# Moving the normalisations and the bf16 casts from ScalarE to GpSimd in a fused attention and feed-forward kernel

## The chip, the cores and the metric

The kernel runs on one core of a Trainium2 chip. The time is the device time of one execution in microseconds; three runs of the kernel before gave 701.38, 702.09 and 694.02 us, the median is 701.38. The engines are named as in the profile: PE (TensorE, matmul; PEld its weight load), DVE (VectorE), ACT (ScalarE), POOL (GpSimd), SP (SyncE, which here only issues DMAs).

## The reference

For x of shape 8 x 512 x 128 (batch, time, features), with a layer norm that has no gain and no bias:

```
ln(x)  = (x - mean) / sqrt(var + 1e-5)
x      = x + ln(attention(ln(x)))
x      = x + ln(ffn(ln(x)))
attention: q = x Wq;  latent = (x Wk + x Wv) Wdown;  k = latent Wup_k;  v = latent Wup_v
           16 heads of width 8; scores = q k^T / sqrt(128) * exp(-0.01 |t - t'|)
           softmax over the keys, times v, all heads side by side, times Wo
ffn:       silu(x Wgate) * (x Wup), then Wdown   (hidden width 384, weights int32 / 127)
```

## The kernel before

**Phases and slots.** A phase `p` is one pass over 32 slots (`SLOTS`). In it three batches are in work at once: batch `p` is in attention (`att`), batch `p + 2` gets its first norm, its q and k projections and their bf16 parts (`pre`), batch `p - 1` gets its output projection, the second norm, the feed-forward part and the last norm (`post`). The phases are -2 to 8. In phases 1 to 5 all three are in work; phase 0 has no `post`, phases 6 and 7 no `pre`, and phase 8 (the tail) only `post`.

**A slot of attention.** Slot `n` treats one pair of heads and one tile of 128 keys. PE computes the scores of slot `n + 1` (`scores`, lines 415, 420, 424), then adds to slot `n` the shift by the row maximum (`shift`, line 435) after DVE has multiplied the diagonal block (`fix`, line 729). ACT takes the exponential (line 603). `scores(n + 1)` waits for the exponential of slot `n - 1`, since the scores have two buffers. Every second slot PE multiplies two slots' probabilities with v (`weighted`, line 459). Behind that stands the slot's job, if it has one (lists `PRE`, `NEXT`, `ATT`, `POST`: "xT" at slot 6, "q" 8, "k" 10, "x1T" 13, "gate" 15, 16, 19, "up" 17, 21, 23, "down" 24 to 29), which all use the one PSUM bank `work`; then two row-maximum score blocks of the group ahead (`row_scores`, line 449), which DVE reduces (`maximum`, line 739).

**The maxima.** The heads are treated in four groups of eight slots. The maxima of group 1, 2, 3 and of the next batch's group 0 are turned by PE at slots 3.5, 11.5, 19.5 and 27.5 (line 507). DVE splits off a first bf16 part and a rest (lines 760, 762), POOL makes the second and third part (lines 867, 869, in its program at slots 4, 12, 20 and 28), SP writes them with six DMAs into the rows of `q_op` (`maxima_in`, line 307), two after each part. PE's `scores(8)`, `scores(16)` and `scores(24)`, issued in slots 7, 15 and 23, wait for all six (line 407).

**The parts of q and k.** ACT copies the projections to `qk` (line 618). For each half (0 is q, 1 is k) POOL multiplies them into `forms` (form, line 285), ACT casts `forms` to the first bf16 part (`first_part`, line 592), POOL subtracts it (rest, line 289), ACT casts the rest to the second part (`second_part`, line 597), POOL subtracts to the third part (third, line 292). SP then writes that half's parts to DRAM with six DMAs (`parts_out`, line 321). In phases -2 and -1 DVE does POOL's share of this (`SPLIT_STEPS_0`).

**A norm.** DVE computes sums and moments (lines 700, 718), the negated mean (`mean_off`, line 721) and the variance plus epsilon (line 722); POOL raises that to -1/2 (`inverse_root`, line 857) and multiplies `mean_off` with it (line 859); ACT applies scale and bias tile by tile, four tiles of 128 x 128 (`norm_apply`, line 583). The four norms are those of x (moments in slot 1, applied by ACT in slots 3 and 4), of the attention output y (6; 7 and 8), of x1 (10; 11 and 12) and of the feed-forward output (30; 31). In the tail DVE takes two of the four tiles (`norm_half`, line 708).

**Order.** Every engine works through its own program in order, and waits on semaphores. In ACT's program slot 11 is: the exponential, `first_part(0)` (which waits for POOL's form), two tiles of the norm of x1. In SP's program the order in a phase is: maxima 1, operand loads, x_res, maxima 2, operand loads, `parts_out(0)`, maxima 3, `parts_out(1)`, maxima 4. In POOL's program slot by slot: maxima, the silu products behind the gates (lines 875 and 877, one slot after each gate), steps of the split (`SPLIT_STEPS`), inverse roots (y at slot 6, x1 at 9, x at 1, the last at 30), and the residual adds (lines 888, 897).

Of the kernel before, what the change touches and what calls it, by code (L numbers as in the profile page):

```python
# [30 lines left out]
P = 128  # L31
# [29 lines left out]
SPLIT_STEPS = ((("form", 0), 10), (("form", 1), 12), (("rest", 0), 13), (("rest", 1), 14),  # L61
               (("third", 0), 18), (("third", 1), 19))
# [60 lines left out]
def sandwich(nc, x, w_q, w_k, w_v, w_o, w_dkv, w_uk, w_uv, w_gate, w_up, w_down, out):  # L123
    with ExitStack() as ctx:
# [47 lines left out]
        mean_off = [sb(f"mean_off{i}", [P, T]) for i in range(4)]  # L172
# [45 lines left out]
        scales_ready = [sem(f"scales_ready_{n}") for n in ("x", "y", "x1", "f")]  # L218
# [355 lines left out]
        def act_phase(act, p, par):  # L574
# [3 lines left out]
            def norm_apply(src, dst, which, b, half):  # L578

                if half == 0:  # L580
                    act.wait_ge(scales_ready[which], b + 1)
                for t in (2 * half, 2 * half + 1):
                    ins = nc.scalar.activation(dst[:, t, :], src[:, t, :], ACT.Identity,  # L583
                                               scale=rstd[which][:, t:t + 1], bias=mean_off[which][:, t:t + 1])
                ins.then_inc(normed[which], 1)

# [12 lines left out]
            for n in range(SLOTS):  # L599
# [41 lines left out]
                if pre:  # L641
                    if n == (11 if att else 9):
                        first_part(0)
                    elif n == (13 if att else 12):
                        first_part(1)
                    elif n == (14 if att else 11):
                        second_part(0)
                    elif n == (16 if att else 14):
                        second_part(1)
                    if n in (3, 4):  # L650
                        norm_apply(x_in, xn, 0, j, n - 3)
# [8 lines left out]
                if post:  # L660

                    if n in (7, 8) and not (ends(p) and n == 8):
                        norm_apply(yn, yn, 1, p - 1, n - 7)
                    elif n in (11, 12) and not (ends(p) and n == 12):
                        norm_apply(x1, x1n, 2, p - 1, n - 11)
                    elif n == 31:
                        norm_apply(yn, yn, 3, p - 1, 0)
                        if not ends(p):
                            norm_apply(yn, yn, 3, p - 1, 1)
# [23 lines left out]
        def dve_phase(dve, p, par):  # L693
# [10 lines left out]
            def norm_half(src, dst, which):  # L704

                dve.wait_ge(scales_ready[which], p)
                for t in (2, 3):
                    ins = nc.vector.tensor_scalar(dst[:, t, :], src[:, t, :], moments[which][:, t, 0:1],
                                                  rstd[which][:, t:t + 1], ALU.subtract, ALU.mult)
                ins.then_inc(normed[which], 1)  # L710
                dve.wait_ge(normed[which], 2 * p)

            def norm_moments(which, b):

                step, st, mo = ln_step[which], stats[which], moments[which]
                wait_alone(dve, "dve", step, 3 * b + 1)
                for t in range(T):
                    ins = nc.vector.bn_aggr(mo[:, t, :], st[:, t, :])
                ins.then_inc(step, 1)
                dve.wait_ge(step, 3 * b + 2)  # L720
                nc.vector.tensor_scalar(mean_off[which][:], mo[:, :, 0], -1.0, None, ALU.mult)
                nc.vector.tensor_scalar(rstd[which][:], mo[:, :, 1], EPS, None, ALU.add).then_inc(step, 1)  # L722
# [127 lines left out]
        def pool_phase(pool, p, par):  # L850
# [3 lines left out]
            def inverse_root(which, b):  # L854

                pool.wait_ge(ln_step[which], 3 * b + 3)
                nc.gpsimd.tensor_tensor(rstd[which][:], rstd[which][:], minus_half[:], ALU.pow).then_inc(root_ready[which], 1)  # L857
                pool.wait_ge(root_ready[which], b + 1)
                nc.gpsimd.tensor_tensor(mean_off[which][:], mean_off[which][:], rstd[which][:],  # L859
                                        ALU.mult).then_inc(scales_ready[which], 1)  # L860

            for n in range(SLOTS):
# [15 lines left out]
                if pre and att:  # L878
                    for step, slot in SPLIT_STEPS:
                        if slot == n:  # L880
                            split(pool, nc.gpsimd, j, *step)
                if post and n == 6:
                    inverse_root(1, p - 1)
                if post and n == 8 and not ends(p):
                    pool.wait_ge(xres_loaded, 16 * p)
                    pool.wait_ge(normed[1], 2 * p)
                    wait(pool, stored, 16 * (p - 1))
                    nc.gpsimd.tensor_tensor(x1[:], yn[:], x_res[:], ALU.add).then_inc(x1_ready, 1)
                if post and n == 9:
                    inverse_root(2, p - 1)  # L890
                if pre and n == 1:
                    inverse_root(0, j)
                if post and n == 30:
                    inverse_root(3, p - 1)
                if post and n == 31 and not ends(p):
# [47 lines left out]
```

## Time and profile before

| what | value |
|---|---|
| runs | 701.38, 702.09, 694.02 us |
| the profiled execution | 694.29 us, its span 692.6 us |
| mean granted TensorE clock | 0.913 |
| PE, DVE, ACT, POOL busy | 80%, 76%, 61%, 32% of the span |
| DMA | 59.39 MB, 86 GB/s |

The span runs from the first to the last instruction; 1.7 us of the execution lie around it. A group of the profile is a line of the kernel with one engine and operation: its busy time, the mean of one instruction, and the idle time of the engine just before. A pause on one engine matters where the chain that ends last goes through it. The granted clock is given as a share of the full 2.4 GHz.

### The profile page before, as it was taken

Reading aid. Unit: us, or ns where it says so; the run is one execution under the profiler, and the core shown is the slowest. Engines: PE = TensorE matmul, PEld = TensorE weight load, DVE = VectorE, ACT = ScalarE, POOL = GpSimd, SP = SyncE. Lnnn points to the kernel's source line nnn. Section 1 sums busy time; section 2 is a strip of 40 time slices with the busy share of each in tenths; the row PEclk is TensorE's granted clock in tenths of the full one; section 3 lists DMA queues with packets and bytes.
Section 4 is the critical chain, followed back from the end, with each engine's and each line's share of the span. In section 5 each row is a group of like instructions: output and inputs, shape, how many; then the busy total and the mean of one; then the engine's idle time right before and its main releaser. Section 6 shows DMA issues by size and latency. Waiting matters only on the chain.

```text
span 692.6 us, 13489 instructions
## 1 busy us (share of the span) xinstructions
PE 552.7 (80%) x4048; PEld 228.7 (33%) x4048; DVE 525.4 (76%) x1783; ACT 423.7 (61%) x590; POOL 222.7 (32%) x242
## 2 busy tenths in 40 slices
PE   3137887887998879987887878988998899889825
PEld 1111433242343324432343323442344234323322
DVE  1449887896879768887886767996788889887434
ACT  3240675577747685677655685676756675667722
POOL 4000153016703373216712274125702231223120
PEclk9995799999999999999998999997999899989957
DMA  3695525352225325442324325161324320000000
GB/s 79 208 185 171 131 57 155 90 124 48 93 94 124 62 49 185 89 99 49 111 91 111 62 47 185 51 137 33 105 96 111 62 48 3 19 16 2 18 15 15
DMA packets 55502, 59.39 MB, mean 86 GB/s; under 512 B 7753, under 2 KB 42697, under 8 KB 55433
## 3 DMA queue, kind: packets, MB, share of 16 engines
q1 hardware_dynamic: 54872, 56.69, 31.9%
q0 software_dynamic: 560, 1.84, 0.9%
q8 instruction: 36, 0.59, 0.4%
q14 instruction: 34, 0.27, 0.1%
HBM read 30.26 MB, written 27.26 MB: 83 GB/s over the span
## 4 chain that ended last, share of the span: by engine, by line
PE 44%; DVE 21%; POOL 8%; issue 8%; ACT 8%; SPq 7%; DMA 2%; DVEq 1%; ACTq 0%; POOLq 0%
PE o_acc L459 12%; DVE max_junk L739 9%; PE rowscore L449 9%; SPq L321 4%; PE work L484 3%; PE work L521 3%; DVE stats L700 3%; PE work L525 3%; SPq L307 3%; PE score L415 3%; ACT probs L603 2%; PE work L500 2%; POOL forms L285 2%; PE score L435 2%; DMA q_op<-neg_max 2%
## 5 line engine op out<-in xcount | busy, mean ns | idle before, releaser
L739 DVE CUSTOM_DVE_ANT_0 max_junk<-rowscore,fix_row 128x512 bf16<-128x512 f32 x512 | 336.1, 684 | 66.3 <-PE rowscore L449 62.4
L603 ACT ACTIVATE probs<-score 128x1024 f32<-128x1024 f32 x256 | 261.5, 1021 | 165.9 <-PE score L435 164.8
L449 PE MATMUL rowscore<-k_op,q_op 48*128 48x512 bf16 x512 | 156.0, 416 | 42.9 <-DVE row_max L739 40.3
L459 PE MATMUL o_acc<-probs,v_op 128*32 128x512 f32 x960 | 142.0, 666 | 0.0
L729 DVE TENSOR_TENSOR score<-score,fix_key 128x256 f32<-128x256 f32 x256 | 109.1, 426 | 16.1 <-PE score L424 16.0
L449 PEld LDWEIGHTS rowscore<-k_op,q_op 48*128 48x128 bf16 x512 | 38.6, 94 | 208.9 <-DVE row_max L739 145.8
L857 POOL TENSOR_TENSOR rstd<-rstd,minus_half 128x4 f32<-128x4 f32 x32 | 32.6, 1017 | 170.8 <-DVE rstd L722 170.8
L415 PE MATMUL score<-q_op,k_op 51*128 51x256 bf16 (+2 forms) x384 | 63.3, 293 | 20.4 <-ACT probs L603 9.7
L435 PE MATMUL score<-q_op,shift_rows 51*128 51x128 bf16 x512 | 64.7, 228 | 8.5 <-DVE score L729 8.5
L420 PE MATMUL score<-q_op,k_op 51*128 51x256 bf16 (+2 forms) x384 | 62.3, 281 | 11.6 <-ACT probs L603 11.4
L867 POOL CAST neg_max<-max_rest 16x128 bf16<-16x128 f32 x32 | 9.0, 280 | 190.8 <-DVE max_rest L762 190.8
L424 PE MATMUL score<-q_op,k_op 48*128 48x128 bf16 x512 | 69.5, 227 | 0.0
L521 PE MATMUL work<-x1n_t,wffn 128*128 128x512 f32 x84 | 48.0, 653 | 1.0
L739 DVE DVE_READ_ACCUMULATOR2_ANT row_max<- 128x1 f32 x512 | 42.0, 82 | 0.0
L435 PEld LDWEIGHTS score<-q_op,shift_rows 51*128 51x128 bf16 x512 | 29.8, 100 | 27.3 <-DVE score L729 20.0
L875 POOL TENSOR_TENSOR th<-th,gates 128x512 f32<-128x512 f32 x21 | 26.6, 1267 | 27.9 <-ACT th L636 27.5
L424 PEld LDWEIGHTS score<-q_op,k_op 48*128 48x128 bf16 x512 | 32.7, 99 | 7.1 <-issue 2.0
L415 PEld LDWEIGHTS score<-q_op,k_op 51*128 51x128 bf16 x384 | 19.8, 96 | 35.9 <-ACT probs L603 16.0
L285 POOL TENSOR_TENSOR forms<-qk,grow 128x1024 f32<-128x1024 f32 x12 | 28.2, 2348 | 8.9 <-ACT qk L618 8.9
L420 PEld LDWEIGHTS score<-q_op,k_op 51*128 51x128 bf16 x384 | 21.2, 98 | 24.5 <-ACT probs L603 15.8
L583 ACT ACTIVATE yn<-yn,mean_off,rstd 128x128 f32<-128x128 f32 x60 | 25.4, 484 | 5.4 <-POOL mean_off L859 5.4
L877 POOL TENSOR_TENSOR th<-th,gates 128x512 f32<-128x512 f32 x21 | 26.7, 1274 | 1.6
(118 smaller groups left out, 643.2 us busy)
## 6 DMA issues: line engine op xcount, KB each, us to landing
qk_rows<-parts SPq DMA_DIRECT2D x32, 384.0 KB, 3.2
q_op<-qk_rows SPq DMA_DIRECT2D x64, 192.0 KB, 3.9
k_op<-qk_rows SPq DMA_DIRECT2D x64, 192.0 KB, 4.8
qk_rows<-parts SPq DMA_DIRECT2D x32, 256.0 KB, 3.3
qk_rows<-parts SPq DMA_DIRECT2D x32, 128.0 KB, 3.1
q_op<-neg_max SPq DMA_DIRECT2D x192, 4.0 KB
x_in<-L_attn_x SPq DMA_DIRECT2D x8, 256.0 KB, 2.8
x_res<-L_attn_x SPq DMA_DIRECT2D x8, 256.0 KB, 4.8
```

The source lines that it names most:

```text
L285: ops.tensor_tensor(forms[:, f, :], qk[:, half:half + 1, :].broadcast_to([P, 2, S]), grow[:], ALU.mult).then_inc(form_ready, 1)
L415: pe.matmul(score[:, n % 2, e, after], k_op[par][rows, KEY_A, h, keys], q_op[par][rows, FORM_A, h, after], start=True, stop=True, skip_gro ...
L420: pe.matmul(score[:, n % 2, e, before], k_op[par][rows, KEY_B, h, keys], q_op[par][rows, FORM_B, h, before], start=True, stop=True, skip_g ...
L424: mm = pe.matmul(score[:, n % 2, e, keys], k_op[par][rows, KEY_A, h, keys], q_op[par][rows, FORM_A, h, keys], start=True, stop=False, skip ...
L435: mm = pe.matmul(score[:, n % 2, e, keys], shift_rows[rows, :], q_op[par][rows, FORM_A, 2 * g + pair, keys], start=False, stop=True, skip_ ...
L449: pe.matmul(rowscore[:, e, :], q_op[batch][rows, FORM_A, h, P * qt:P * qt + P], k_op[batch][rows, KEY_A, h, :], start=True, stop=True).the ...
L459: mm = pe.matmul(o_acc[32 * i:32 * i + 32, :], v_op[par][:, kt, g * HG + i, :], probs[:, (n + i // 2) % 4, i % 2, :], start=kt == 0, stop= ...
L521: mm = pe.matmul(ffn_bank(p, kind, i), wffn[:, 0 if kind == "gate" else 1, i, :], x1n_t[:], start=True, stop=True)
L603: nc.scalar.activation(probs[:, n % 4], score[:, n % 2], ACT.Exp, scale=SCORE_SCALE).then_inc(exp_done, 1)
L729: nc.vector.tensor_tensor(block_, block_, fix_key[:, None, :].broadcast_to([P, 2, P]), ALU.mult).then_inc(fixed, 1)
L739: nc.vector.tensor_tensor_reduce(out=max_junk[:, e, :], in0=rowscore[:, e, :], in1=fix_row[:, first:first + S], scale=1.0, scalar=-3.0e38, ...
L857: nc.gpsimd.tensor_tensor(rstd[which][:], rstd[which][:], minus_half[:], ALU.pow).then_inc(root_ready[which], 1)
```

## The change

The four norms are applied by POOL directly behind its inverse root, as (x - mean) * rstd with DVE's moments, four tiles at a time (two in the tail, where DVE keeps its two). `mean_off` and the semaphores `scales_ready` go, with DVE's line 721 and POOL's line 859. In phases 0 to 5 the four casts to the first and second part go from ACT to POOL as steps of `SPLIT_STEPS`, and that list gets new slots. In phases -2 and -1 ACT keeps the casts.

```diff
--- before.py
+++ after.py
@@ -58,8 +58,8 @@
         (19, "gate", 2), (21, "up", 1), (23, "up", 2),
         (24, "down", 0), (25, "down", 1), (27, "down", 2), (29, "down", 3))
 
-SPLIT_STEPS = ((("form", 0), 10), (("form", 1), 12), (("rest", 0), 13), (("rest", 1), 14),
-               (("third", 0), 18), (("third", 1), 19))
+SPLIT_STEPS = ((("form", 0), 10), (("cast", 0, 0), 11), (("rest", 0), 12), (("form", 1), 13), (("cast", 0, 1), 14),
+               (("third", 0), 15), (("cast", 1, 0), 17), (("rest", 1), 18), (("cast", 1, 1), 19), (("third", 1), 21))
 SPLIT_STEPS_0 = ((("form", 0), 9), (("rest", 0), 11), (("form", 1), 12), (("third", 0), 13),
                  (("rest", 1), 14), (("third", 1), 16))
 LEAD = 12
@@ -169,7 +169,6 @@
         stats = [sb(f"stats{i}", [P, T, 6]) for i in range(4)]
         moments = [sb(f"moments{i}", [P, T, 2]) for i in range(4)]
         rstd = [sb(f"rstd{i}", [P, T]) for i in range(4)]
-        mean_off = [sb(f"mean_off{i}", [P, T]) for i in range(4)]
 
 
         ident = sb("ident", [P, P])
@@ -215,7 +214,6 @@
         form_ready, part1_ready, rest1_ready = sem("form_ready"), sem("part1_ready"), sem("rest1_ready")
         part2_ready, part3_ready = sem("part2_ready"), sem("part3_ready")
         root_ready = [sem(f"root_ready_{n}") for n in ("x", "y", "x1", "f")]
-        scales_ready = [sem(f"scales_ready_{n}") for n in ("x", "y", "x1", "f")]
         normed = [sem(f"normed_{n}") for n in ("x", "y", "x1", "f")]
         tanh_ready, product_ready, silu_ready = sem("tanh_ready"), sem("product_ready"), sem("silu_ready")
         ln_step = [sem(f"ln_step_{n}") for n in ("x", "y", "x1", "f")]
@@ -575,15 +573,6 @@
             pre, load, att, post = runs(p)
             j, nxt = p + 2, 1 - par
 
-            def norm_apply(src, dst, which, b, half):
-
-                if half == 0:
-                    act.wait_ge(scales_ready[which], b + 1)
-                for t in (2 * half, 2 * half + 1):
-                    ins = nc.scalar.activation(dst[:, t, :], src[:, t, :], ACT.Identity,
-                                               scale=rstd[which][:, t:t + 1], bias=mean_off[which][:, t:t + 1])
-                ins.then_inc(normed[which], 1)
-
             def first_part(half):
 
                 f = slice(2 * half, 2 * half + 2)
@@ -638,17 +627,15 @@
                         if i == 0:
                             act.wait_ge(x1_ready, p)
                         nc.scalar.copy(yn[:, i, :], ffn_bank(p, kind, i)).then_inc(job_read, 1)
-                if pre:
-                    if n == (11 if att else 9):
+                if pre and not att:
+                    if n == 9:
                         first_part(0)
-                    elif n == (13 if att else 12):
+                    elif n == 12:
                         first_part(1)
-                    elif n == (14 if att else 11):
+                    elif n == 11:
                         second_part(0)
-                    elif n == (16 if att else 14):
+                    elif n == 14:
                         second_part(1)
-                    if n in (3, 4):
-                        norm_apply(x_in, xn, 0, j, n - 3)
                 if isinstance(p, int) and p == -1 and n == 15:
                     act.wait_ge(distances_cut, 2)
                     nc.scalar.activation(fix_row[:], fix_row[:], ACT.Exp, scale=2 * DECAY)
@@ -657,16 +644,6 @@
                         act.wait_ge(turned, m + 1)
                         src = score[:, 1, m, 0:HID] if m < 2 else o_acc[:, 0:HID]
                         nc.scalar.copy(wffn[:, m], src.rearrange("p (j q) -> p j q", j=J)).then_inc(turned_copied, 1)
-                if post:
-
-                    if n in (7, 8) and not (ends(p) and n == 8):
-                        norm_apply(yn, yn, 1, p - 1, n - 7)
-                    elif n in (11, 12) and not (ends(p) and n == 12):
-                        norm_apply(x1, x1n, 2, p - 1, n - 11)
-                    elif n == 31:
-                        norm_apply(yn, yn, 3, p - 1, 0)
-                        if not ends(p):
-                            norm_apply(yn, yn, 3, p - 1, 1)
 
         @block.scalar
         def _(act):
@@ -703,7 +680,7 @@
 
             def norm_half(src, dst, which):
 
-                dve.wait_ge(scales_ready[which], p)
+                dve.wait_ge(root_ready[which], p)
                 for t in (2, 3):
                     ins = nc.vector.tensor_scalar(dst[:, t, :], src[:, t, :], moments[which][:, t, 0:1],
                                                   rstd[which][:, t:t + 1], ALU.subtract, ALU.mult)
@@ -718,7 +695,6 @@
                     ins = nc.vector.bn_aggr(mo[:, t, :], st[:, t, :])
                 ins.then_inc(step, 1)
                 dve.wait_ge(step, 3 * b + 2)
-                nc.vector.tensor_scalar(mean_off[which][:], mo[:, :, 0], -1.0, None, ALU.mult)
                 nc.vector.tensor_scalar(rstd[which][:], mo[:, :, 1], EPS, None, ALU.add).then_inc(step, 1)
 
             def fix(n):
@@ -855,9 +831,25 @@
 
                 pool.wait_ge(ln_step[which], 3 * b + 3)
                 nc.gpsimd.tensor_tensor(rstd[which][:], rstd[which][:], minus_half[:], ALU.pow).then_inc(root_ready[which], 1)
-                pool.wait_ge(root_ready[which], b + 1)
-                nc.gpsimd.tensor_tensor(mean_off[which][:], mean_off[which][:], rstd[which][:],
-                                        ALU.mult).then_inc(scales_ready[which], 1)
+                wait_alone(pool, "pool", root_ready[which], b + 1)
+
+            def norm_apply(src, dst, which, tiles=range(T)):
+
+                for t in tiles:
+                    ins = nc.gpsimd.tensor_scalar(dst[:, t, :], src[:, t, :], moments[which][:, t, 0:1],
+                                                  rstd[which][:, t:t + 1], ALU.subtract, ALU.mult)
+                    if t % 2:
+                        ins.then_inc(normed[which], 1)
+
+            def cast(half, part):
+
+                f = slice(2 * half, 2 * half + 2)
+                if part == 0:
+                    wait_alone(pool, "pool", spilled[half], 16 * DMAS_OUT * j)
+                    wait_alone(pool, "pool", form_ready, 2 * j + half + 1)
+                else:
+                    wait_alone(pool, "pool", rest1_ready, 2 * j + half + 1)
+                nc.gpsimd.tensor_copy(parts[:, part, f, :], forms[:, f, :]).then_inc((part1_ready, part2_ready)[part], 1)
 
             for n in range(SLOTS):
                 for kind, i in jobs_of(p, n - .5):
@@ -877,10 +869,15 @@
                         nc.gpsimd.tensor_tensor(th[:, i % 2], th[:, i % 2], gates[:, i % 2], ALU.add).then_inc(silu_ready, 1)
                 if pre and att:
                     for step, slot in SPLIT_STEPS:
-                        if slot == n:
+                        if slot != n:
+                            continue
+                        if step[0] == "cast":
+                            cast(*step[1:])
+                        else:
                             split(pool, nc.gpsimd, j, *step)
                 if post and n == 6:
                     inverse_root(1, p - 1)
+                    norm_apply(yn, yn, 1, range(2) if ends(p) else range(T))
                 if post and n == 8 and not ends(p):
                     pool.wait_ge(xres_loaded, 16 * p)
                     pool.wait_ge(normed[1], 2 * p)
@@ -888,10 +885,13 @@
                     nc.gpsimd.tensor_tensor(x1[:], yn[:], x_res[:], ALU.add).then_inc(x1_ready, 1)
                 if post and n == 9:
                     inverse_root(2, p - 1)
+                    norm_apply(x1, x1n, 2, range(2) if ends(p) else range(T))
                 if pre and n == 1:
                     inverse_root(0, j)
+                    norm_apply(x_in, xn, 0)
                 if post and n == 30:
                     inverse_root(3, p - 1)
+                    norm_apply(yn, yn, 3, range(2) if ends(p) else range(T))
                 if post and n == 31 and not ends(p):
                     pool.wait_ge(normed[3], 2 * p)
                     nc.gpsimd.tensor_tensor(x1[:], yn[:], x1[:], ALU.add).then_inc(out_ready, 1)
```

## Rows read from the trace of the kernel before

**Rows 1.** The page, first part: busy time (share of the span) and number of instructions.

```profile
PE 552.7 (80%) x4048; PEld 228.7 (33%) x4048; DVE 525.4 (76%) x1783; ACT 423.7 (61%) x590; POOL 222.7 (32%) x242
```

**Rows 2.** The page, the chain that ended last, by engine.

```profile
PE 44%; DVE 21%; POOL 8%; issue 8%; ACT 8%; SPq 7%; DMA 2%; DVEq 1%; ACTq 0%; POOLq 0%
```

**Rows 3.** Waits, whole span: engine and line, what it waited for, total us, times, longest.

```profile
ACT parts L592 <- POOL forms L285: 11.4, 6, 2.1
...
PE score L415 <- DMA q_op<-neg_max: 5.9, 7, 1.4
```

**Rows 4.** Timeline of ACT, phase 4: start us, duration us, ..., idle before and releaser.

```profile
397.33 1.02 ACT L603 ACTIVATE probs<-score 128x1024 f32<-128x1024 f32 x1 [0.54 <-PE score L435]
400.48 1.04 ACT L592 CAST parts<-forms 128x1024 bf16<-128x1024 f32 x1 [2.13 <-POOL forms L285]
401.44 0.87 ACT L583 ACTIVATE x_res<-x,mean_off,rstd 128x128 f32<-128x128 f32 x2
402.22 1.00 ACT L603 ACTIVATE probs<-score 128x1024 f32<-128x1024 f32 x1
```

**Rows 5.** Timeline of PE, phase 4, slots 12 to 24, and slot 0 of phase 5.

```profile
399.03 0.22 PE L435 MATMUL score<-q_op,shift_rows 51*128 51x128 bf16 x2
...
403.27 0.34 PE L420 MATMUL score<-q_op,k_op 51*128 51x384 bf16 x2 [2.50 <-ACT probs L603]
...
405.43 1.93 PE L459 MATMUL o_acc<-probs,v_op 128*32 128x512 f32 x8
...
409.74 0.33 PE L415 MATMUL score<-q_op,k_op 51*128 51x384 bf16 x2
...
410.11 1.07 PE L459 MATMUL o_acc<-probs,v_op 128*32 128x512 f32 x8
...
415.43 0.28 PE L415 MATMUL score<-q_op,k_op 51*128 51x256 bf16 x2 [0.93 <-ACT probs L603]
...
427.46 0.34 PE L415 MATMUL score<-q_op,k_op 51*128 51x384 bf16 x2 [1.37 <-DMA q_op<-neg_max]
...
449.80 0.28 PE L415 MATMUL score<-q_op,k_op 51*128 51x256 bf16 x2 [0.60 <-ACT probs L603]
```

**Rows 6.** Windows: stretch, length, PE, PEld, DVE, ACT, POOL busy, granted clock, DMA, GB/s.

```profile
406.00:408.00 2.00, 2.00 (x12) 0.34 (x6) 0.86 (x3) 2.00 (x3) 1.61 (x1) 0.50 0.97 182
```

**Rows 7.** Timeline of POOL, phase 4.

```profile
396.74 1.02 POOL L857 TENSOR_TENSOR rstd<-rstd,minus_half 128x4 f32<-128x4 f32 x1 [2.62 <-DVE rstd L722]
...
398.01 2.36 POOL L285 TENSOR_TENSOR forms<-qk,grow 128x1024 f32<-128x1024 f32 x1
```

**Rows 8.** Timeline of SP's queue, phase 4.

```profile
418.41 4.29 SPq L321 DMA_DIRECT2D qk_rows<-parts  x6
422.88 3.45 SPq L307 DMA_DIRECT2D q_op<-neg_max  x6
```

**Rows 9.** Groups of POOL by line and shape: busy us, mean ns, idle before.

```profile
L875 POOL TENSOR_TENSOR th<-th,gates 128x512 f32<-128x512 f32 x21 | 26.6, 1267 | 27.9 <-ACT th L636 27.5
L289 POOL TENSOR_TENSOR forms<-forms,parts 128x1024 f32<-128x1024 f32 x12 | 25.4, 2122 | 4.6 <-ACT parts L592 4.6
...
L869 POOL TENSOR_TENSOR neg_max<-max_rest,neg_max 16x128 bf16<-16x128 f32 x32 | 13.4, 418 | 2.6
L867 POOL CAST neg_max<-max_rest 16x128 bf16<-16x128 f32 x32 | 9.0, 280 | 190.8 <-DVE max_rest L762 190.8
...
L859 POOL TENSOR_TENSOR mean_off<-mean_off,rstd 128x4 f32<-128x4 f32 x32 | 6.4, 201 | 2.5
...
L908 POOL IOTA grow<- 128x1024 f32 x1 | 1.0, 992 | 0.0
...
L906 POOL TENSOR_SCALAR_AFFINE_SELECT ident<-ident 128x128 f32<-128x128 f32 x1 | 0.3, 291 | 0.2 <-POOL ident L904 0.2
```

**Rows 10.** Timeline of PE, phase 0, slot 14.

```profile
104.50 0.34 PE L415 MATMUL score<-q_op,k_op 51*128 51x384 bf16 x2 [1.21 <-ACT probs L603]
```

**Rows 11.** Timeline of ACT, the tail: norm of y.

```profile
667.46 0.88 ACT L583 ACTIVATE yn<-yn,mean_off,rstd 128x128 f32<-128x128 f32 x2 [3.02 <-POOL mean_off L859]
```

## The prediction

> **What bounds the kernel now.** I read the busy shares first: no engine is full, PE is at 80%, DVE at 76%, ACT at 61%, and POOL, to which the work goes, at 32% [rows 1]. So neither is ACT's relief worth its busy time, nor POOL's load free: what counts is which wait ends last. The chain that ended last runs mostly through PE and DVE, and ACT and POOL have 8% each [rows 2]. The waits then name two that come once a phase: ACT's cast waited for POOL's form 6 times, up to 2.1 us, and PE's scores waited for the DMAs of the maxima 7 times, up to 1.4 us (rows of this wait on PE's own queue) [rows 3]. Where they bite is seen in one phase; I took phase 4 (about 378 to 447 us), and phases 1 to 5 have the same pattern.
>
> **Stall A, slots 11 to 15.** ACT finishes exponential 11 at 398.35 and then stands in its program before the cast of slot 11, which waits for POOL until 400.48; behind the cast stand two norm tiles, and only then exponential 12, at 402.22 [rows 4]. Its input was ready long before: PE had shifted slot 12 at 399.03 to 399.25, and then idled 2.50 us until scores(14) at 403.27 [rows 5]. After the idle the granted clock falls, to 0.50, which is the 1.2 GHz level, in 406 to 408 us [rows 6]; the four products with v that take 1.07 us take 1.93 [rows 5]. With about four us of it, PE's loss is 0.9 us (the one product) to 2 us (half of four); I take 1.7 and call it the lull.
>
> **Stall B, slot 23.** scores(24) waited 1.37 us for the maxima's DMAs, to 427.46 [rows 5]. SP could not send them, as it was still issuing the q half's parts, 418.41 to 422.70, and then took 3.45 us for its six [rows 8].
>
> **The change, step by step (phases 1 to 5, times of phase 4).**
>
> *ACT* loses 12 norm tiles and four casts a phase. Worth something are those that held up an exponential: stall A (2.50), the 0.93 us at 415.43, behind the second cast of k, and the 0.60 us in slot 31 to 0, behind the last norm [rows 5]. The other tiles lie beside PE's and DVE's work; I cost them at nothing.
>
> *POOL's price of a norm tile* (128 x 128, one tensor input, two operations) is in no row. Nearest are the select on 128 x 128 with 291 ns, the cast of 128 columns with 280, and from above the two-input operation on 128 columns with 418 [rows 9]. I take 0.30 us, 1.2 for a norm; 1.7 at the upper end. *A cast* of 1024 columns: from below the iota that writes 1024 columns in 992 ns, from above the two-input 1024-column operation with 2122 [rows 9]. A one-input cast is nearer to the first: the 128-column cast plus 896 more columns at the iota's pace (0.86 ns each) is 1.05 us. I take 1.05; four cost 4.2, at the upper end 8.5.
>
> The Trainium skill (GPSIMD Engine Reference, "Elementwise — side-by-side cycle accounting") speaks against the change: ordinary elementwise work belongs on VectorE, and it gives about 1.8 cycles an element for a tight loop on POOL, though "1-input is roughly line-rate" stands under "Engine selection". By 1.8 cycles a cast would take about 1.7 us, an estimate from that page; four of them put off scores(24) by 2.6 us more, and the sum below would be 13 us higher, 688. No row decides between the two; by the rival with dear casts, below, that rule has its chance.
>
> *POOL's chain to scores(16).* DVE's moments of x1 release the inverse root at 396.74 [rows 7]. Root 1.02 (+0.08 until its own semaphore), norm 1.2, form 2.36, cast 1.05 and 0.1 for its wait: 402.55. Only now come the maxima 2, of which DVE has its part ready by then (it stands before it in slot 12, POOL two slots behind); POOL's second part takes 0.28 (402.85). SP's six DMAs and their landing took 422.88 to 427.46, 4.58 us; two are 1.15, so four and the landing 3.43 [rows 5, 8]. scores(16) can start at 406.3. When does PE want them? Exponential 12 now runs at 399.3, scores(14) at 400.6; scores(16) came 6.47 us behind scores(14) with the lull in it, so 405.4 without. Thus a new wait of some 0.9 us stands where stall A was: the maxima are late next. Before, scores(16) started at 409.74 with the lull behind it; now at 406.3 with, I assume, a lull still to come: 1.7 us gained, and with the 0.93 at 415.43, 2.6.
>
> *POOL's chain to scores(24).* From the third part of maxima 2 (403.35) POOL has no pause: rest 2.12, form 2.36, cast 1.05, third 2.13, two gates' four products 4 x 1.27, cast 1.05, rest 2.12, cast 1.05, and about 0.7 of waits on its own results: 421.05 [rows 7, 9]. Then the second part (421.4) and 3.43: 424.8. PE would want it at 426.1 - 2.6 = 423.5. So stall B stays, at 1.3 us, but 2.7 us earlier than 427.46. SP is no longer in the way: the third part of q is done by 411.3, its six DMAs by 415.6. What is queued behind: POOL's gate products are at most 0.5 us later than before, and DVE's product with "up" stands behind them; the third part of k is done at 426.5, SP sends it and is free by 430.5, ten us before maxima 4. Gain per phase 2.7 + 0.6 = 3.3, in five phases 16.5.
>
> *Phase 0* has no root before its form, so POOL has room between form and maxima. Its PE waited 1.21 us at 104.50 behind ACT's casts [rows 10]; with a part of its lull, 2. *Phases 6 and 7*: only the 0.60, together 1.2. *Tail*, three norms in line: POOL's `mean_off` goes (201 ns and a semaphore, 0.3), and two ACT tiles of 0.88 become two of POOL's, 0.6, beside DVE's two [rows 9, 11]: 0.55 x 3 = 1.6. If POOL and DVE held each other up there, this is nought. *Head*: two norms of four tiles, 0.3 and about 0.4 each, 1.4. DVE's `mean_off` is hidden or 0.1.
>
> **Sum.** 16.5 + 2 + 1.2 + 1.6 + 1.4 = 22.7; the profiled execution of 694.29 us becomes 671.6. That execution lies 7.1 us below the median of the runs; two of three runs are near 702, so the level is not settled, and I put half of the gap on top: 675.
>
> **Rivals.**
>
> *The stalls close up.* PE's wants of 405.4 and 423.5 are close to what POOL delivers. If the waits fall below what lets the clock drop, up to two lulls a phase go: 2 x 1.7 x 5 = 17, so 655 to 658. For it: the new waits are 0.9 and 1.3 where A was 2.50. Against: 1.37 us at B sufficed for a lull. Chance 0.13.
>
> *POOL's casts are dear, and it is the bound.* At 1.7 a cast nothing is won at scores(24) and the time is 688; with 2.12 a cast and 0.42 a tile POOL is 1.6 us later at scores(16) and 4.8 at scores(24): 429.6, 2.1 later than before. Per phase -2.1 + 0.6, times 5 = -7.5, against +2 + 1.2 + 1.5 elsewhere: about 697, or up to 702 at the upper level. Within 2%, or just beyond. For it: every two-input row of POOL, and its full program from slot 10 to 21. Chance 0.20.
>
> *Slower: the maxima wait behind POOL in slot 20.* That POOL's price hangs on the operation is seen in the power: 1.02 us for four columns, against 201 ns for a product [rows 7, 9]. If a norm tile with its two pointers took as much, 1.0, the norm of x1 is 4.1, and with dear casts scores(24) comes at 432: 4.6 later, times 5 is 23 lost, 3 + 2 + 1.2 given back, and some 6 lost in head (four tiles of 1.0 against 1.65 and 0.3, twice) and tail (two against 0.88 and 0.3, three times): about 717. It decides from where a norm and four casts together exceed the 5.4 that I take by 2.7 (nothing gained at B); 2% slower wants about 6 more. Chance 0.07.
>
> *The forecast's case*: chance 0.60.
>
> Range: the forecast's own is 665 to 685 (half the lulls gone; casts of 1.4, upper level). To hold 8 in 10 it reaches to the closed stalls and most of the dear casts: 656 to 695. About 2% is what a measurement tells from no change; from 701.38, faster by that means under 687.4. Faster: 0.56 + 0.13 + 0.02 = 0.71; same 0.23; slower 0.06.
>
> **What would show it.** Right: no pause of ACT before its exponential 12, and PE's 2.50 us at scores(14) gone; a wait of scores(16) and of scores(24) for `q_op<-neg_max` in phases 1 to 5, POOL busy without pause from slot 10 to 21; parts of q sent before maxima 3; POOL's cast near 1.05 us, its norm tile near 0.30; ACT below 50% and POOL above 45% busy. Wrong: casts of 1.6 us and more, or DVE slower beside POOL (its row maximum takes the same time now whether POOL works or not). If the clock falls in slots 12 to 16 although no wait exceeds 0.5 us, my price of the lull is wrong.

## The result and the profile after

The changed kernel took 691.58 us in the median of 20 runs (681.45 to 702.06), the kernel before 699.36 in the median of 20 (692.94 to 703.91). The ratio is 0.9839 with a 95% interval of 0.9801 to 0.9877: faster, by 1.6%, 11.3 us of 699.36. The ratio compares the faster executions of each kernel, since those of one program differ with their granted clock (here 681.45 us at 0.924 and 702.06 us at 0.893); between the two medians of 20 lie only 7.8 us, 1.1%. I had forecast 675 us, from a gain of 22.7 us on the profiled execution. The time lies in the range, but the gain is half of what I expected or less, and "faster by over 2%", to which I gave 0.71, did not happen.

The profiled execution took 682.67 us, its span 680.9, 11.7 us less than before; so it shows the gain that the ratio gives, and its parts can be read from it. The page of the changed kernel, first part, then its groups of POOL that are new (line, engine, operation, shapes, count, busy us, mean ns):

```profile
PE 547.9 (80%) x4048; PEld 231.8 (34%) x4048; DVE 522.6 (77%) x1751; ACT 359.3 (53%) x444; POOL 336.5 (49%) x356
```

```profile
L839 POOL TENSOR_SCALAR yn<-yn,moments,rstd 128x128 f32<-128x128 f32 x60 | 47.1, 797 | 3.0 <-POOL rstd L833 2.1
...
L852 POOL CAST parts<-forms 128x1024 bf16<-128x1024 f32 x24 | 24.8, 1035 | 1.8 <-POOL forms L283 0.7 <-POOL forms L287 0.7
```

ACT went from 61% to 53% (I had said below 50%), POOL from 32% to 49% [rows 1]. The cast costs what I had taken (1.05). The norm tile does not: 0.80 us against my 0.30, and against the 0.42 that I had for its upper end. The waits of the changed kernel:

```profile
PE score L413 <- DMA q_op<-neg_max: 18.8, 7, 4.2
```

Before, this was 5.9 us on PE, at most 1.4 [rows 3]. Five of the seven waits are now those of scores(16) in phases 1 to 5: 2.75, 4.23, 2.86, 4.21 and 4.18 us. The wait of ACT's cast for POOL's form is gone. In phase 4, the timeline of POOL, which answers to [rows 7]:

```profile
391.10 1.03 POOL L833 TENSOR_TENSOR rstd<-rstd,minus_half 128x4 f32<-128x4 f32 x1 [3.73 <-DVE rstd L698]
392.34 3.12 POOL L839 TENSOR_SCALAR x_res<-x,moments,rstd 128x128 f32<-128x128 f32 x4 [0.21 <-POOL rstd L833]
395.43 2.37 POOL L283 TENSOR_TENSOR forms<-qk,grow 128x1024 f32<-128x1024 f32 x1
397.97 1.04 POOL L852 CAST parts<-forms 128x1024 bf16<-128x1024 f32 x1 [0.17 <-POOL forms L283]
398.95 0.28 POOL L859 CAST neg_max<-max_rest 16x128 bf16<-16x128 f32 x1
```

and of PE, which answers to [rows 5] (the first row is scores(14), then scores(16), the gate behind it, and scores(24)):

```profile
394.83 0.49 PE L418 MATMUL score<-q_op,k_op 51*128 51x384 bf16 x2
...
402.69 0.34 PE L413 MATMUL score<-q_op,k_op 51*128 51x384 bf16 x2 [4.21 <-DMA q_op<-neg_max]
...
403.17 2.08 PE L519 MATMUL work<-x1n_t,wffn 128*128 128x512 f32 x2
...
421.11 0.35 PE L413 MATMUL score<-q_op,k_op 51*128 51x384 bf16 x2
```

scores(14) and scores(24) wait for nothing now (for scores(24) I had forecast a wait of 1.3 us); scores(16) waits 4.21 us, since the maxima 2 stand in POOL's program behind root, norm, form and cast. The queue of SP tells the rest of that phase: its six DMAs for maxima 2 are drawn out to 7.75 us by POOL, while q's parts go out at 407.92, eight us ahead of maxima 3:

```profile
393.82 7.75 SPq L305 DMA_DIRECT2D q_op<-neg_max  x6
...
407.92 3.85 SPq L319 DMA_DIRECT2D qk_rows<-parts  x6
416.01 3.45 SPq L305 DMA_DIRECT2D q_op<-neg_max  x6
```

Windows of the changed kernel (columns as in [rows 6]) around the new wait:

```profile
388.00:398.00 10.00, 9.07 (x75) 3.44 (x71) 9.82 (x38) 5.88 (x7) 6.52 (x7) 1.00 0.01 3
398.00:402.00 4.00, 0.49 (x6) 0.10 (x2) 1.69 (x7) 0.31 (x1) 3.92 (x5) 1.00 0.01 3
402.00:406.00 4.00, 3.31 (x14) 1.10 (x16) 0.46 (x2) 1.71 (x3) 3.92 (x3) 0.61 0.80 182
406.00:421.00 15.00, 14.47 (x109) 5.26 (x105) 13.43 (x41) 10.52 (x13) 14.44 (x13) 0.99 0.34 112
```

From 398 to 402 us PE works 0.49 us and then stands still, while POOL is busy for 3.92 us. Behind that the clock falls (mean 0.61 of full speed in 402 to 406 us, and 0.50, the 1.2 GHz level, in 404 to 406): the lull that I had assumed. POOL is busy for 28.8 of the 33 us from 388 to 421, and without a pause from the norm to the third part of k.

**By stage.** Marks are the starts of the inverse roots; what I had forecast for the same stretch stands beside.

| stretch | before, us | after, us | gain | forecast |
|---|---|---|---|---|
| start to the root of x1 in phase 1 | 161.95 | 161.83 | 0.1 | 3.4 |
| four phases, to the same root in phase 5 | 312.99 | 304.09 | 8.9 | 13.2 |
| to the tail's root of y | 191.17 | 187.11 | 4.1 | 4.5 |
| to the end of the span | 26.49 | 27.87 | -1.4 | 1.6 |
| all | 692.6 | 680.9 | 11.7 | 22.7 |

The gain of the four phases is not where I had put it. From the root of x1 to the start of scores(24) they gained 1.1 us together (30.4 us a phase before, 30.2 after), where I had 10.8; from there to the next root of x1 they gained 7.8, where I had 2.4. Of these 7.8 us, 2.9 lie between scores(24) and scores(30); the other 4.9, up to the next root, I have not followed to a cause.

### The profile page after: what moved, and what is told of

It reads as the page before. It is cut to its first block, busy times and chain, and to the rows that moved or that the text cites. A ratio compares the mean times of both kernels' runs of the same rounds, so it can differ in the third digit from the quotient of the medians.

```text
span 680.9 us, 13451 instructions
## 1 busy us (share of the span) xinstructions
PE 547.9 (80%) x4048; PEld 231.8 (34%) x4048; DVE 522.6 (77%) x1751; ACT 359.3 (53%) x444; POOL 336.5 (49%) x356
## 4 chain that ended last, share of the span: by engine, by line
PE 47%; DVE 24%; issue 10%; POOL 7%; ACT 4%; SPq 3%; DMA 2%; DVEq 1%; POOLq 0%; ACTq 0%
PE o_acc L457 12%; DVE max_junk L715 12%; PE rowscore L447 10%; PE work L519 5%; PE work L482 3%; PE work L523 3%; DVE stats L677 3%; PE score L413 3%; PE work L498 2%; POOL x_res L839 2%; SPq L305 2%; DVE score L705 2%; PE score L433 2%; POOL forms L283 2%; ACT probs L592 2%
## 5 line engine op out<-in xcount | busy, mean ns | idle before, releaser
L592 ACT ACTIVATE probs<-score 128x1024 f32<-128x1024 f32 x256 | 262.1, 1024 | 216.0 <-PE score L433 215.1
L447 PE MATMUL rowscore<-k_op,q_op 48*128 48x512 bf16 x512 | 157.8, 414 | 44.2 <-DVE row_max L715 41.1
L457 PE MATMUL o_acc<-probs,v_op 128*32 128x512 f32 x960 | 137.0, 645 | 0.0
L413 PE MATMUL score<-q_op,k_op 51*128 51x256 bf16 (+2 forms) x384 | 65.0, 290 | 23.1 <-DMA q_op<-neg_max 18.8
L422 PE MATMUL score<-q_op,k_op 48*128 48x128 bf16 x512 | 72.9, 226 | 0.0
L433 PE MATMUL score<-q_op,shift_rows 51*128 51x128 bf16 x512 | 66.3, 227 | 7.5 <-DVE score L705 7.5
L418 PE MATMUL score<-q_op,k_op 51*128 51x256 bf16 (+2 forms) x384 | 65.7, 281 | 0.0
L519 PE MATMUL work<-x1n_t,wffn 128*128 128x512 f32 x84 | 51.1, 692 | 1.0
L839 POOL TENSOR_SCALAR yn<-yn,moments,rstd 128x128 f32<-128x128 f32 x60 | 47.1, 797 | 3.0 <-POOL rstd L833 2.1
L422 PEld LDWEIGHTS score<-q_op,k_op 48*128 48x128 bf16 x512 | 34.5, 99 | 8.2 <-issue 3.3
L283 POOL TENSOR_TENSOR forms<-qk,grow 128x1024 f32<-128x1024 f32 x12 | 28.2, 2351 | 8.9 <-ACT qk L607 8.9
L413 PEld LDWEIGHTS score<-q_op,k_op 51*128 51x128 bf16 x384 | 19.9, 95 | 34.7 <-DMA q_op<-neg_max 20.3
L523 PE MATMUL work<-wffn,hid 128*128 128x128 f32 x168 | 26.2, 292 | 0.7 <-DVE attn L726 0.3
```

The lines of the kernel that those rows point to most:

```text
L413: pe.matmul(score[:, n % 2, e, after], k_op[par][rows, KEY_A, h, keys], q_op[par][rows, FORM_A, h, after], start=True, stop=True, skip_gro ...
L418: pe.matmul(score[:, n % 2, e, before], k_op[par][rows, KEY_B, h, keys], q_op[par][rows, FORM_B, h, before], start=True, stop=True, skip_g ...
L422: mm = pe.matmul(score[:, n % 2, e, keys], k_op[par][rows, KEY_A, h, keys], q_op[par][rows, FORM_A, h, keys], start=True, stop=False, skip ...
L433: mm = pe.matmul(score[:, n % 2, e, keys], shift_rows[rows, :], q_op[par][rows, FORM_A, 2 * g + pair, keys], start=False, stop=True, skip_ ...
L447: pe.matmul(rowscore[:, e, :], q_op[batch][rows, FORM_A, h, P * qt:P * qt + P], k_op[batch][rows, KEY_A, h, :], start=True, stop=True).the ...
L457: mm = pe.matmul(o_acc[32 * i:32 * i + 32, :], v_op[par][:, kt, g * HG + i, :], probs[:, (n + i // 2) % 4, i % 2, :], start=kt == 0, stop= ...
```

## The experiments

All ratios are against the kernel before, measured in the same session on the same chip. Theory 1 is that the price of the norm of x1 in POOL's chain to the maxima 2 took the gain; theory 2 that it went elsewhere. The code shown is shortened.

**e1, the norm of x1 alone back on ACT.**

```
 inverse_root(2, p - 1)
-norm_apply(x1, x1n, 2, ...)            # POOL, slot 9
+act: norm_apply(x1, x1n, 2, p - 1, n - 11)   # ACT, slots 11 and 12, with mean_off
```

> Changed kernel, but the norm of x1 alone (the one that stands between POOL's root and its form in slot 9) is applied by ACT again in slots 11 and 12. Theory 1 (the norm of x1, 3.13 us instead of the 1.2 I took, delays maxima 2 and makes the 4.2 us wait of scores(16)): that wait falls to about 1.3 us, the phase gets 2 to 3 us shorter, the time 10 to 14 us below the changed kernel's. Theory 2 (POOL's part in the chain is not it; the gain was lost to the clock or to contention with the rest of POOL's new load): within 3 us of the changed kernel.

Measured: 674.76 us, ratio 0.9633 (0.9575 to 0.9690). The wait of scores(16) in phase 4:

```profile
384.65 0.34 PE L415 MATMUL score<-q_op,k_op 51*128 51x384 bf16 x2 [1.13 <-DMA q_op<-neg_max]
```

4.2 became 1.1 (1.1 in all of phases 1 to 5), and the time fell by 2.1% of the kernel before, about 14 us. Theory 1 holds, with its numbers; theory 2 fails.

**e2, the same work in another order.**

```
-SPLIT_STEPS = ((("form", 0), 10), (("cast", 0, 0), 11), ...
+SPLIT_STEPS = ((("form", 0), 9), (("cast", 0, 0), 9), ...
```

> Changed kernel with the same work, but POOL makes the form of q and its first cast in slot 9 ahead of the root of x1, in the 3.7 us in which it idled there. Theory 1: the form and cast (3.4 us) leave the chain from DVE's moments to maxima 2; the wait of scores(16) falls from 4.2 to about 0.8 us, the time to 12 to 17 us below the changed kernel's. Theory 2: POOL does the same work in all, so within 3 us of the changed kernel.

Measured: 671.16 us, ratio 0.9554 (0.9489 to 0.9619), 20 us below the changed kernel.

```profile
384.41 1.03 POOL L833 TENSOR_TENSOR rstd<-rstd,minus_half 128x4 f32<-128x4 f32 x1 [0.91 <-DVE rstd L698]
```

```profile
392.49 0.34 PE L413 MATMUL score<-q_op,k_op 51*128 51x384 bf16 x2 [0.68 <-DMA q_op<-neg_max]
```

The gain is larger than the 12 to 17 us that I had expected. POOL now idles 0.91 us ahead of the root instead of 3.73, and scores(16) waits 0.68 (0.6 to 0.7 in the five phases). POOL is as busy as in the changed kernel (337.3 us against 336.5): not the amount of its work, but what stands ahead of the maxima is what counts.

**e3 and e4, the two halves of the change alone.** Both are the changed kernel or the one before with half of the diff; e4 keeps the old `SPLIT_STEPS` with the casts on ACT.

> Kernel before with the casts alone moved to POOL, in the changed kernel's slots; norms stay with ACT. Theory 1: ACT's stand before exponential 12 goes, maxima 2 are out about 8.7 us after the root of x1 starts, the wait of scores(16) is about 1.3 us; 20 to 25 us below the kernel before, that is about 10 below the changed kernel. Theory 2: the gain comes from both parts by their share of ACT's time (25 of 77 us), so about 4 us below the kernel before.

> Changed kernel with the casts on ACT and the order of the split as before; only the norms are on POOL. Theory 1: ACT's cast of slot 11 waits for root, norm of 3.13 us and form, so exponential 12 comes 2.2 us later than in the kernel before, and the wait of scores(24) stays; with 3 to 4 us lost in head and tail the time is 5 to 15 us above the kernel before. Theory 2: two thirds of ACT's relief, so 8 us below the kernel before.

Measured: e3 675.30 us, ratio 0.9649 (0.9594 to 0.9704); e4 714.98 us, ratio 1.0180 (1.0093 to 1.0266). The casts with their new slots are worth -3.5%, the norms cost 1.8% (0.9 to 2.7), and the product of the two ratios, 0.982, is the changed kernel's 0.984. In e4 the waits name the place (waits of the whole span, as in [rows 3]):

```profile
ACT parts L581 <- POOL forms L283: 26.4, 6, 5.2
...
PE score L418 <- ACT probs L592: 22.5, 5, 4.7
```

ACT's cast waited for the form up to 2.1 us before [rows 3], now 5.2: the norm stands ahead of the form, and PE's 2.50 us became 4.7.

**e5, the order alone, nothing moved.** One number in the kernel before, `(("form", 0), 10)` to `(("form", 0), 9)`.

> Kernel before with one number changed: POOL makes the form of q in slot 9, ahead of the root of x1; no work is moved to another engine. Theory 1 (what held ACT before exponential 12 was POOL's place for the form, not ACT's load): the cast of slot 11 finds its form ready, stall A of 2.5 us shrinks to under 0.5 and its lull with it, stall B stays; 10 to 18 us below the kernel before. Theory 2 (ACT's load counts): within 3 us of the kernel before.

Measured: 687.86 us, ratio 0.9743 (0.9653 to 0.9833). PE in phase 4, scores(14) and scores(24):

```profile
390.19 0.34 PE L420 MATMUL score<-q_op,k_op 51*128 51x384 bf16 x2 [0.25 <-ACT probs L603]
...
413.55 0.34 PE L415 MATMUL score<-q_op,k_op 51*128 51x384 bf16 x2 [0.95 <-DMA q_op<-neg_max]
```

Of stall A 0.25 us is left, stall B stays (0.95). So stall A was a matter of POOL's order; ACT's load did not make it. The size is less sure than the cause: the six times reach from 675.36 to 697.56 us, the ratio gives 18 us (2.6%, at least 1.7), and the median lies 12 us (1.7%) below that of the kernel before. By either measure it is worth at least as much as the whole change (11.3 and 7.8 us).

**e6, POOL's prices.**

```
+nc.gpsimd.tensor_scalar(dst, src[:, 0:128], ptr1, ptr2, subtract, mult)   # L918, 919
+nc.gpsimd.tensor_scalar(dst, src[:, 0:128], ptr1, None, mult)             # L920, 921
+nc.gpsimd.tensor_scalar(dst, src[:, 0:128], 2.0, 1.0, mult, add)          # L922, 923
+nc.gpsimd.tensor_scalar(dst, src[:, 0:128], 2.0, None, mult)              # L924, 925
+nc.gpsimd.tensor_scalar(dst, src[:, 0:512], ptr1, ptr2, subtract, mult)   # L926
+nc.gpsimd.tensor_tensor(dst[4 x 128], src[4 x 128], v[4, broadcast], subtract)  # L927
```

> Changed kernel with a list of POOL instructions on idle tiles ahead of its first phase; only their durations are read. What a norm tile's 0.80 us hangs on: if on its two pointer operands, the same with two immediate numbers takes about 0.3 us; if on its two operations, one operation with a pointer takes about 0.3 and two with immediates 0.8; if on the columns, 512 columns take about 3.1 us and immediates make no difference.

Timeline of POOL, start us and duration us:

```profile
4.49 0.79 POOL L919 TENSOR_SCALAR probs<-probs 128x128 f32<-128x128 f32 x1
5.27 0.61 POOL L920 TENSOR_SCALAR probs<-probs 128x128 f32<-128x128 f32 x1
...
6.43 0.29 POOL L922 TENSOR_SCALAR probs<-probs 128x128 f32<-128x128 f32 x1
...
6.96 0.53 POOL L924 TENSOR_SCALAR probs<-probs 128x128 f32<-128x128 f32 x1
...
7.98 2.08 POOL L926 TENSOR_SCALAR probs<-probs 128x512 f32<-128x512 f32 x1
10.02 1.04 POOL L927 TENSOR_TENSOR probs<-probs 128x512 f32<-128x512 f32 x1
...
11.57 0.60 POOL L931 CAST max_junk<-probs 128x512 bf16<-128x512 f32 x1
```

With two operations, two pointers cost 0.79 and two immediate numbers 0.29; with one operation, a pointer costs 0.61 and an immediate 0.53. So none of my three pure cases fits. In the form of the norm, with two operations, pointers instead of immediates make the difference, and with immediates my 0.30 would have been right; with one operation they add only 0.08. The two-operation cases also differ in what they compute (subtract and multiply against multiply and add), which was not tried apart. Why one immediate alone is dearer than two stays open. The pointer form grows with the columns too: (2.08 - 0.79) / 384 = 3.4 ns each, against (1.035 - 0.60) / 512 = 0.85 for the cast.

**e7 and e8, norms where they are cheap.** e7 is e2 with ACT's old share of the norms in the phases without attention; e8 also gives the norm of x1 to ACT.

> As e2_form_first, but in the phases without attention (-2, -1 and the tail) the norms are shared out as in the kernel before: ACT takes the four tiles of x and two of each in the tail. Theory 1 (in the head a norm on POOL took 1.2 us more, in the tail 0.57 more from root to sums than in the kernel before): 3 to 5 us below e2_form_first. Theory 2 (head and tail are hidden): the same as e2_form_first.

> As e7_ends_on_act, with the norm of x1 on ACT in every phase. Theory 1: with form and cast ahead of the root, maxima 2 wait for POOL no longer than the root; the norm's 3.1 us leave the chain, but two exponentials are held by 0.87 us each; 0 to 4 us below e7_ends_on_act. Theory 2 (PE and DVE bound what is left): no difference.

Measured: e7 662.66 us, ratio 0.9479 (0.9425 to 0.9532), 0.75% or 5 us below e2, but the intervals overlap, so the times alone do not show it; e8 663.67 us, ratio 0.9433 (0.9369 to 0.9497), not to be told from e7. The traces do show what e7 does at the ends: from the start to POOL's inverse root of phase 0 it takes 74.23 us (e2 76.23), from the tail's root of y to the end of the span 26.2 us (e2 28.2), 3.9 us less together.

**e9, the third part of q late.**

```
-... (("third", 0), 15), (("cast", 1, 0), 17), (("rest", 1), 18), (("cast", 1, 1), 19), ...
+... (("cast", 1, 0), 17), (("rest", 1), 18), (("cast", 1, 1), 19), (("third", 0), 19), ...
```

> Changed kernel, but POOL makes the third part of q in slot 19, just ahead of maxima 3, in place of slot 15; the same instructions, another order. Theory 1 (the wait of scores(24) went because SP has q's parts behind it by slot 16): SP again issues 4.3 us of q's parts before maxima 3, POOL makes these about 2 us later, the wait of scores(24) comes back with 4 to 6 us a phase; 20 to 35 us above the changed kernel. Rival (it went because PE came later to scores(24), held by its new wait at scores(16)): at most 5 us above the changed kernel.

Measured: 739.02 us, ratio 1.0562 (1.0513 to 1.0611), 7% above the changed kernel, some 50 us. SP's queue and PE in phase 3:

```profile
361.81 4.75 SPq L319 DMA_DIRECT2D qk_rows<-parts  x6
366.75 3.46 SPq L305 DMA_DIRECT2D q_op<-neg_max  x6
```

```profile
371.35 0.50 PE L413 MATMUL score<-q_op,k_op 51*128 51x384 bf16 x2 [7.20 <-DMA q_op<-neg_max]
```

Stall B comes back, larger (7.2 us in this phase, 6.2 to 6.7 in the four others; I had said 4 to 6), because the maxima 3 stand again behind the parts, on SP and on POOL. scores(16) waits here as long as in the changed kernel (4.1 to 4.2 us), so a PE that comes later is by itself not enough to lose stall B: the order of the parts is needed. That PE's lateness helps in the changed kernel is not excluded by it. I had expected 20 to 35 us and not 50. Longer waits are a part of the excess, and the mean granted clock of the span was lower, 0.883 against 0.919; the two were not separated.

**e10, a norm at two thirds of the price; e11, all together.**

```
-for t in tiles: tensor_scalar(dst[:, t], src[:, t], mean[t], rstd[t], subtract, mult)
+tensor_tensor(dst, src, mean broadcast along 128 columns, subtract)
+tensor_tensor(dst, dst, rstd broadcast along 128 columns, mult)
```

> Changed kernel in which POOL applies each norm by two operations over all its columns at once (subtract the mean, multiply by the inverse root, both broadcast along the 128 columns) in place of four tiles with two pointers each. From e6_price_list: 512 columns with a broadcast operand took 1.04 us, so a norm takes about 2.2 us where it took 3.13, about half of the way back to the 1.2 I had taken. Theory 1: the wait of scores(16) falls from 4.2 to about 3.2 us, with head and tail 7 to 9 us below the changed kernel. Theory 2 (the norm's price is not what cost the gain): within 3 us of it.

> e7_ends_on_act with the broadcast norm of e10 where POOL has the norm. Theory 1: the wait of scores(16) was 0.7 us a phase in e7, and with 0.9 us less in POOL's chain it goes, at times with its lull: 3 to 8 us below e7_ends_on_act. Rival (what is left of that wait is SP's six DMAs behind DVE's part, not POOL): no difference.

Measured: e10 681.11 us, ratio 0.9732 (0.9691 to 0.9774), 1.1% or 7.5 us below the changed kernel; e11 659.62 us, ratio 0.9454 (0.9400 to 0.9508). In e10, phase 4:

```profile
399.00 0.34 PE L414 MATMUL score<-q_op,k_op 51*128 51x384 bf16 x2 [3.25 <-DMA q_op<-neg_max]
```

With the norm at 2.2 us the wait is 3.25, with 3.13 it is 4.21, without the norm 1.1: the wait follows the price one to one. The 7.5 us below the changed kernel are what theory 1 expected. e11 has no wait of scores(16) left, but can't be told from e7 (its gain of 3 us in the median is within both intervals); the wait that was left, 0.7 us, is worth no more than that. e7, e8 and e11 beat both kernels by 5 to 6% and 4%.

## Why the prediction was wrong, step by step

*What bounds the kernel, stalls A and B*: right. e5 takes A away alone, e9 brings B back.

*POOL's price of a norm tile*: the step that failed. I took it from the select (291 ns) and the cast (280) of [rows 9], operations without a pointer, and took the two-input operation (418) as the upper end. Measured 0.797; a norm 3.13 us and not 1.2. e1 and e10 show that this price cost the time. I named an operation whose price has nothing to do with its columns, the power, and gave 1.0 a tile a chance only in the rival that ends slower; 0.80 lay nearly there.

*POOL's chain to scores(16)*: form, cast, the second part and SP's 3.43 us came as worked out; from the root to scores(16) it was 11.59 us where I had 9.56, the norm's 1.9 and little else. *What PE wants* was the second miss in this step: 405.4 was 8.7 us behind the root, measured 7.4 (402.69 - 4.21 - 391.10). The cause is a misread row. What I took for scores(16) in the kernel before, 409.74 [rows 5], is scores(17). scores(14) and scores(15) are the two with 384 columns of line 420, and scores(16) is the first of line 415 behind them (kernel before, phase 4):

```profile
404.95 0.34 PE L420 MATMUL score<-q_op,k_op 51*128 51x384 bf16 x2
...
407.69 0.53 PE L415 MATMUL score<-q_op,k_op 51*128 51x384 bf16 x2
```

So scores(16) came 4.42 us behind scores(14) (407.69 - 403.27), and not 6.47. Without the 0.86 us that the product with v lost at the low clock that is 3.6; in the changed kernel the stretch is 3.65 without a wait (394.83 to 398.48). With it, my sum would have had PE's want at 7.4 us behind the root (3.86 to scores(14) and 3.6), and a wait of 2.2 even with a norm of 1.2 us. The new wait was 4.2 in phase 4 and not 0.9: 2.0 us as POOL's chain was longer, 1.3 as PE wanted it earlier. Nor was there a gain of 1.7 us at scores(16): it came 10.95 us behind the root before and 11.59 after. The waits of scores(16) are 18.2 us in the five phases; in e2 they are 3.3, and it is 20 us faster.

*POOL's chain to scores(24)*: its wait was to stay at 1.3 us; it went, with its lull. Two things came together. SP had the parts out early, which I had forecast and e9 shows to be needed. And PE came later: 18.4 us behind scores(16) where I had 17.2 (423.5 - 406.3), the same misread row again (counted from 407.69 it was 18.4 before too, up to where the wait began), and scores(16) itself was late by its longer wait. POOL's second part of maxima 3 began at 416.82; with its 0.28 and the 3.43 us the rows were there at about 420.5, an estimate from my own terms, and PE came at 421.11. The 2.7 us a phase that I had forecast up to scores(24) were 0.3 measured. Most of the 8.9 us of the table came behind it and by no step of mine; that the stretch has two thirds of my 13.2 is in part luck.

*Phases 5 to 7*: 4.1 of 4.5, right in the number alone: 0.3 of the 2.7 us up to scores(24) of phase 5, 3.8 of the 1.8 behind it. *Phase 0*: 3.3 us gained from its first inverse root to the next (66.7 before, 63.4 after), where I had 2; PE had waited 1.00 us for ACT once more, 2 us ahead of the 1.21 of [rows 10]. *Head and tail*: the same mis-sized term. A norm of four tiles costs 3.13 us against ACT's 1.65 and 0.2 for `mean_off`; in the tail, root to sums of x1 took 2.98 us before and now 3.55 (653.03 to 656.58, rows below). I had 1.4 us of gain in the head, and POOL's first root of phase 0 came 1.8 us later (76.19, before 74.36); I had 1.6 in the tail, and lost 1.4. e7 took both back. POOL and DVE hardly held each other up: DVE's two tiles took 0.66 us, before 0.60, and its row maximum 0.685 us in both kernels.

```profile
653.03 1.03 POOL L833 TENSOR_TENSOR rstd<-rstd,minus_half 128x4 f32<-128x4 f32 x1 [3.70 <-DVE rstd L698]
654.11 0.66 DVE L685 TENSOR_SCALAR yn<-yn,moments,rstd 128x128 f32<-128x128 f32 x2 [1.16 <-POOL rstd L833]
654.18 1.64 POOL L839 TENSOR_SCALAR yn<-yn,moments,rstd 128x128 f32<-128x128 f32 x2
```

*POOL's casts are dear* (0.20): wrong, 1.035 us. The Trainium skill (GPSIMD Engine Reference, "Engine selection") has one-input work at roughly line rate; for the cast this trace agrees, with 1.035 us for 1024 columns and 0.85 ns for each further column. For one-input work with pointers it does not: 3.4 ns a column in e6.

*The level of the runs*: half of the 7.1 us gap on top was a fair guess for the kernel before (median 699.36, 5.1 us above its profiled execution). The changed kernel's median lies 8.9 us above its own, so part of the distance from 675 to 691.58 is level and no step of the sum.

## What to carry to other kernels

Price an operation that moves to another engine by its operand kinds as well as its columns: where the trace has no row with the same kinds (here per-partition pointers), the range must reach to the dearest small operation of that engine. Name each row by the code before a time is taken from it: which of several like rows scores(16) is follows from its line and its number of columns, and the wrong one hid 1.3 us of a wait. Before moving work, look for the engine's idle stretch just ahead of the wait: one number in the order (e5) was worth at least the whole change, and the same order on top of it (e2) more than doubled its gain. On an engine that also carries a short, urgent step for others (here 0.7 us of maxima), all that stands ahead of it in program order is on the path one to one.

## What the runs showed of the hardware that was not expected

POOL's `tensor_scalar` on 128 columns (e6): with two operations 0.79 us with two pointers and 0.29 with two immediates; with one operation 0.61 with a pointer and 0.53 with an immediate. A `tensor_tensor` on 512 columns took 1.27 us with two full operands [rows 9] and 1.04 with a broadcast one (e6), so that a norm by two of them (2.2 us, e10) beats four tiles with pointers (3.13 us). The inverse root, a power on four columns, took 1.03 us, as long as a cast of 1024 columns.
